# The last dense tile of an early-fusion layer: products ahead of the weights, the gelu kept in the large buffer, the multiplication read from PSUM

### Which function is being tuned?

```python
h = concatenate([patch_embedding(x), txt], axis=1)      # (16, 16 + 128, 128), f32
h = h + taylor_attention(layernorm(h))                   # causal, second order, 8 heads
q = layernorm(h).reshape(-1, 128)                        # the queries of the expert layer
sub = einsum('nhcf,hcef->nhce', q @ Wq.T + bq, keys)     # 8 heads, 2 halves, 128 keys each
# top 8 of each half, then the best 8 of their 64 sums: 64 experts (i*128 + j) for each token
w_down, w_up = w_down_embed[indices], w_up_embed[indices]   # two tables of 16384 x 128
x = einsum('nd,nhkd->nhk', q, w_down)
vals = gelu(x) * softmax(best_s)
out = h + einsum('nhk,nhkd->nd', vals, w_up)
```

### Which lines change?

Only the last dense tile is done otherwise. Its products come first: the first four slices in the last dense step, ahead of the transposes that bring the chosen indices to `scal`, the others behind, through the four banks of `A` instead of the two of `X`. The gelu is written into `gd`, and three gathered quarters stand among the products. Then the weights are built chunk by chunk; VectorE multiplies them from PSUM onto `gd` (`merge`). From the fourth chunk on ScalarE builds the one-hot rows `hot_i` as relu(1 - (i - number)^2), with four squares and a relu, and VectorE builds `hot_w` alone. Two gathered quarters stand in the chunks and the last one between the halves of the sums.

```diff
--- before.py
+++ after.py
@@ -219,6 +219,7 @@
         s_prod_p, s_gelu, s_weighed = sem("s_prod_p"), sem("s_gelu"), sem("s_weighed")
         s_table = [sem(f"s_table{n}") for n in range(WBUF)]
         s_sum_p = sem("s_sum_p")
+        s_merged, s_off, s_hot_i = sem("s_merged"), sem("s_off"), sem("s_hot_i")
         s_gathering, s_searching = sem("s_gathering"), sem("s_searching")
@@ -255,6 +256,13 @@
             return [(tile(i - 1, 0), 0, 0), (tile(i - 1, 0), 0, 1), None]
         LAST = [(tile(GROUPS - 2, 0), 0, q) for q in (2, 3)] + [(tile(GROUPS - 2, 1), 1, q) for q in range(QUARTERS)]
+        FINAL = GROUPS - 1
+        EARLY, HOTS_DVE = 4, HOTS_BUF - 1
+        BEHIND = {5: 3, 11: 4}
         def stored(t):
             n = t // GATHERED
@@ -347,12 +355,23 @@
                 dense(i)
                 for j in range(gathers(i)):
                     gathered(i, j)
-            i = GROUPS - 1
-            stream_down(i, range(WBUF_FREE))
+            i = FINAL
+            for s in range(SLICES):
+                if s >= WBUF:
+                    sp.wait_ge(s_prod_p, i * SLICES + (s - WBUF + 1))
+                else:
+                    sp.wait_ge(s_sum_p, (i - 1) * SLICES + (SLICES - WBUF + s + 1))
+                sp.dma_start(wbuf(s), down_t[s, :, :]).then_inc(s_table[s % WBUF], 16)
             store_dense(i - 1)
-            stream_down(i, range(WBUF_FREE, SLICES))
             store_gathered(tile(i - 1, 0))
-            stream_up(i, range(SLICES))
+            for s in range(SLICES):
+                if s >= WBUF:
+                    sp.wait_ge(s_sum_p, i * SLICES + (s - WBUF + 1))
+                else:
+                    sp.wait_ge(s_prod_p, (i + 1) * SLICES - (WBUF - s - 1))
+                if s == WBUF_FREE:
+                    sp.wait_ge(s_wgt_p, (i + 1) * CHUNKS)
+                sp.dma_start(wbuf(s), up_t[s, :, :]).then_inc(s_table[s % WBUF], 16)
             store_dense(i)
             store_gathered(tile(i - 1, 1))
             sp.wait_ge(s_outd, 16 * GROUPS)
@@ -466,6 +485,26 @@
                         act.wait_ge(s_weighed, i * SLICES + (s - GELU_BUF + 1))
                     nc.scalar.activation(act_x[:, s % GELU_BUF, :], X[:, s % 2, :],
                                          ACT.Gelu_apprx_tanh).then_inc(s_gelu, 1)
+            def gelu_last(i, slices):
+                for s in slices:
+                    act.wait_ge(s_prod_p, i * SLICES + (s + 1))
+                    nc.scalar.activation(gd[:, s * SL * P:(s + 1) * SL * P], A[:, s % 4, :],
+                                         ACT.Gelu_apprx_tanh).then_inc(s_gelu, 1)
+            def hot_rows(i, s):
+                if s == HOTS_BUF - 1:
+                    act.wait_ge(s_prod_p, (i + 1) * SLICES)
+                act.wait_ge(s_wgt_p, i * CHUNKS + (s - HOTS_BUF + 1))
+                for n in range(CP):
+                    ins = nc.scalar.activation(hot_i[:, s % HOTS_BUF, n, :], number[:], ACT.Square, scale=-1.0,
+                                               bias=scal[:, 0, CP * s + n:CP * s + n + 1])
+                ins.then_inc(s_off, 1)
+                act.wait_ge(s_off, s - HOTS_DVE + 1)
+                nc.scalar.activation(hot_i[:, s % HOTS_BUF, :, :], hot_i[:, s % HOTS_BUF, :, :], ACT.Relu, scale=-1.0,
+                                     bias=1.0).then_inc(s_hot_i, 1)
             def project(f, patch=None, b=None, fill=nothing):
@@ -566,13 +605,21 @@
                 for j in range(gathers(i)):
                     gathered_step(i, j)
             i = GROUPS - 1
-            for n, (t, j, q) in enumerate(LAST):
+            for n, (first, end) in enumerate(((0, 8), (8, 16), (16, SLICES))):
+                t, j, q = LAST[n]
                 gelu(t, q)
-                if n < 2:
-                    copy_weights(i, range(n * CHUNKS // 2, (n + 1) * CHUNKS // 2))
-                elif n < 4:
-                    gelu_dense(i, range((n - 2) * SLICES // 2, (n - 1) * SLICES // 2))
+                gelu_last(i, range(first, end))
                 scale_up(t, q)
+            for s in range(CHUNKS):
+                if s + HOTS_DVE < CHUNKS:
+                    hot_rows(i, s + HOTS_DVE)
+                if s in BEHIND:
+                    t, j, q = LAST[BEHIND[s]]
+                    gelu(t, q)
+                    scale_up(t, q)
+            t, j, q = LAST[-1]
+            gelu(t, q)
+            scale_up(t, q)
         @block.vector
         def _(dve):
@@ -688,7 +735,7 @@
                 link(nc.vector.tensor_tensor(dst.rearrange("p (h k) -> p h k", k=K), ex[:],
                                              sm[:].unsqueeze(2).to_broadcast([P, PH, K]), ALU.mult))
-            def one_hots(i, chunks):
+            def one_hots(i, chunks, rows=True):
                 for s in chunks:
                     if s == 0:
@@ -699,7 +746,8 @@
                     buf = s % HOTS_BUF
                     for n in range(CP):
                         i_of, j_of, w_of = (scal[:, a, CP * s + n:CP * s + n + 1] for a in range(3))
-                        nc.vector.tensor_scalar(hot_i[:, buf, n, :], number[:], i_of, None, ALU.is_equal)
+                        if rows:
+                            nc.vector.tensor_scalar(hot_i[:, buf, n, :], number[:], i_of, None, ALU.is_equal)
                         last = nc.vector.tensor_scalar(hot_w[:, buf, n, :], number[:], j_of, w_of, ALU.is_equal,
                                                        ALU.mult)
                     last.then_inc(s_hot, 1)
@@ -712,6 +760,17 @@
                     dve.wait_ge(s_gelu, i * SLICES + (s + 1))
                     part = gd[:, s * SL * P:(s + 1) * SL * P]
                     nc.vector.tensor_tensor(part, part, act_x[:, s % GELU_BUF, :], ALU.mult).then_inc(s_weighed, 1)
+            def merge(i, s):
+                if s == 0:
+                    dve.wait_ge(s_gelu, (i + 1) * SLICES)
+                dve.wait_ge(s_wgt_p, i * CHUNKS + (s + 1))
+                for h in range(2):
+                    part = gd_h[:, :, h, CP * s:CP * s + CP]
+                    last = nc.vector.tensor_tensor(
+                        part, part, A[:, 2 * (s % 2) + h, :].rearrange("p (n j) -> p j n", n=CP), ALU.mult)
+                last.then_inc(s_merged, 1)
             def normalize(f, par, patch=None):
@@ -879,17 +938,27 @@
                 for j in range(gathers(i)):
                     gathered_step(i, j)
             i = GROUPS - 1
-            for n, (t, j, q) in enumerate(LAST):
-                dots(t, j, q)
-                if n == 0:
-                    result_dense(i - 1)
-                if n == 2:
-                    result(t - 1)
-                if n < 2:
-                    one_hots(i, range(n * CHUNKS // 2, (n + 1) * CHUNKS // 2))
-                elif n < 4:
-                    weigh(i, range((n - 2) * SLICES // 2, (n - 1) * SLICES // 2))
-                factors(t, j, q)
+            dots(*LAST[0])
+            result_dense(i - 1)
+            factors(*LAST[0])
+            dots(*LAST[1])
+            one_hots(i, range(HOTS_DVE))
+            factors(*LAST[1])
+            dots(*LAST[2])
+            result(LAST[2][0] - 1)
+            factors(*LAST[2])
+            for s in range(CHUNKS):
+                if s + HOTS_DVE < CHUNKS:
+                    if s == 0:
+                        dve.wait_ge(s_prod_p, (i + 1) * SLICES)
+                    one_hots(i, [s + HOTS_DVE], rows=False)
+                if s - 1 in BEHIND:
+                    factors(*LAST[BEHIND[s - 1]])
+                merge(i, s)
+                if s in BEHIND:
+                    dots(*LAST[BEHIND[s]])
+            dots(*LAST[-1])
+            factors(*LAST[-1])
             result_dense(i)
             result(tile(i - 1, 1))
@@ -973,12 +1042,42 @@
                         last = mm(X[:, s % 2, n * P:(n + 1) * P], w[:, n, :], q2Td[:], start=True, stop=True)
                     last.then_inc(s_prod_p, 1)
+            def products_last(i, slices):
+                for s in slices:
+                    w = table(i, s, 0)
+                    if s >= 4:
+                        pe.wait_ge(s_gelu, i * SLICES + (s - 3))
+                    for n in range(SL):
+                        last = mm(A[:, s % 4, n * P:(n + 1) * P], w[:, n, :], q2Td[:], start=True, stop=True)
+                    last.then_inc(s_prod_p, 1)
+            def weights_last(i, s):
+                pe.wait_ge(s_hot, i * CHUNKS + (s + 1))
+                if s >= HOTS_DVE:
+                    pe.wait_ge(s_hot_i, s - HOTS_DVE + 1)
+                if s >= 2:
+                    pe.wait_ge(s_merged, s - 1)
+                else:
+                    pe.wait_ge(s_gelu, (i + 1) * SLICES)
+                buf = s % HOTS_BUF
+                for n in range(CP):
+                    for h in range(2):
+                        r = slice(h * NK, (h + 1) * NK)
+                        last = mm(A[:, 2 * (s % 2) + h, n * P:(n + 1) * P], hot_i[r, buf, n, :],
```

(27 more changed lines are left out.)

### What does the profiler show before the change?

The page is one execution under the profiler, slowest core; times in us unless marked ns, Lnnn a source line. Parts: engine busy times, 40 slices in busy tenths (PEclk is TensorE's granted clock), DMA queues, the critical chain, the costliest instruction groups (busy, mean ns, idle before and its releaser), DMA issues.

```text
span 1168.7 us, 21297 instructions
## 1 busy us (share of the span) xinstructions
PE 986.3 (84%) x6557; PEld 739.0 (63%) x6557; DVE 898.7 (77%) x4795; ACT 553.7 (47%) x1427; POOL 774.5 (66%) x789
## 2 busy tenths in 40 slices
PE   8887885889976898976798987698987698987999
PEld 6344444677754676763677674567674467774777
DVE  2875989696789697789788679789688969598550
ACT  2103355564354565245556244756344747427570
POOL 1077777777777777757776766776775777775700
PEclk8897888899977899978899979799988889998999
DMA  2033353687743587743577744377753378673764
GB/s 86 3 102 104 102 153 106 211 274 231 225 150 108 171 273 251 242 124 107 154 243 248 241 130 135 106 251 255 231 184 121 104 227 282 217 240 102 250 202 156
DMA packets 98691, 207.48 MB, mean 178 GB/s; under 512 B 19473, under 2 KB 24338, under 8 KB 98578
## 3 DMA queue, kind: packets, MB, share of 16 engines
q0 software_dynamic: 36864, 100.71, 29.2%
q1 hardware_dynamic: 61138, 105.15, 26.9%
q10 hardware_dynamic: 576, 0.26, 0.1%
HBM read 204.87 MB, written 1.18 MB: 176 GB/s over the span
## 4 chain that ended last, share of the span: by engine, by line
PE 60%; DVE 24%; ACT 7%; issue 6%; POOL 3%; DMA 0%; DVEq 0%
PE X L973 16%; PE X L984 15%; PE ACC L939 10%; DVE stage L703 6%; PE A L960 5%; DVE stage L702 5%; PE A L1072 4%; DVE rows L608 3%; POOL rows L408 3%; DVE top_i L637 3%; ACT rows L448 2%; PE B L1048 2%; DVE top L634 1%; PE A L1073 1%; PE X L903 1%
## 5 line engine op out<-in xcount | busy, mean ns | idle before, releaser
L408 POOL DMA_INDIRECT rows<-in_table,idx x768 | 770.7, 1004 | 331.6 <-issue 233.5
L448 ACT ACTIVATE rows<-rows,vals 128x128 f32<-128x128 f32 x768 | 229.5, 391 | 10.9 <-DVE vals L616 10.9
L960 PE MATMUL A<-stage 64*128 64x128 f32 x1536 | 136.0, 336 | 103.9 <-issue 59.5
L973 PE MATMUL X<-q2Td,stage 128*128 128x128 f32 x1536 | 201.4, 293 | 19.2 <-ACT stage L467 19.2
L973 PEld LDWEIGHTS X<-q2Td,stage 128*128 128x128 f32 x1536 | 196.0, 206 | 29.3 <-issue 26.9
L939 PE MATMUL ACC<-rows,ident 128*128 128x512 f32 x384 | 199.0, 659 | 10.5 <-ACT rows L448 10.4
L960 PEld LDWEIGHTS A<-stage 64*128 64x128 f32 x1536 | 120.5, 236 | 120.6 <-issue 72.6
L984 PEld LDWEIGHTS X<-stage,gd 128*128 128x128 f32 x1536 | 174.8, 192 | 5.3 <-issue 5.3
L984 PE MATMUL X<-stage,gd 128*128 128x128 f32 x1536 | 176.8, 275 | 0.0
L714 DVE TENSOR_TENSOR gd<-gd,stage 128x512 f32<-128x512 f32 x192 | 126.0, 690 | 63.4 <-ACT stage L467 62.6
L467 ACT ACTIVATE stage<-X 128x512 f32<-128x512 f32 x192 | 114.0, 596 | 123.6 <-PE X L973 123.6
(11 more groups left out here) (152 smaller groups left out, 881.7 us busy)
## 6 DMA issues: line engine op xcount, KB each, us to landing
stage<-in_down_t SPq DMA_DIRECT2D x192, 256.0 KB, 4.3
stage<-in_up_t SPq DMA_DIRECT2D x192, 256.0 KB, 3.9
rows<-in_table,idx POOLq DMA_INDIRECT x768
h<-in_txt SPq DMA_DIRECT2D x16, 64.0 KB, 2.8
gd<-in_patches SPq DMA_DIRECT2D x1, 768.0 KB
out<-res SPq DMA_DIRECT2D x10, 64.0 KB
gd<-in_wq_ffn SPq DMA_DIRECT2D x1, 512.0 KB, 6.0
gd<-in_keys SPq DMA_DIRECT2D x1, 512.0 KB, 6.4
```

The source lines that it names most:

```text
L408: nc.gpsimd.indirect_dma_start(rows[:, k, :], None, table, bass.IndirectOffsetOnAxis(ap=idx[:, j, k:k + 1], axis=0)).then_inc(s_rows[c], 16)
L448: ins = nc.scalar.activation(up, up, ACT.Copy, scale=vals[:, k:k + 1])
L960: last = mm(A[:, 2 * (s % 2) + h, n * P:(n + 1) * P], hot_i[r, buf, n, :], hot_w[r, buf, n, :], start=True, stop=True)
L973: last = mm(X[:, s % 2, n * P:(n + 1) * P], w[:, n, :], q2Td[:], start=True, stop=True)
```

### How long did it take before?

| what | value |
|---|---|
| time, median of 3 runs | 1171.5 us (1169.68 to 1172.91) |
| profiled execution: time, span | 1170.41 us, 1168.7 us |
| busy over the span: PE, DVE, ACT, POOL | 84%, 77%, 47%, 66% |
| mean of a gelu of 128 x 512 on ACT (L467) | 596 ns |
| mean of a weights copy of 128 x 512 on ACT (L457) | 591 ns |
| 1055 to 1070 us: DVE busy, granted clock of PE | 15.00 of 15 us, 0.89 |
| 1085 to 1100 us: DMA share, rate | 0.96, 334 GB/s |
| 1130 to 1145 us: PE busy, DVE busy | 15.00 us, 1.95 us |

### Did it help?

The kernel needs nearly the same time, 0.34% more.

The changed kernel takes 1175.14 us (median of 9 runs, 1173.43 to 1179.09) against 1171.59 us (median of 9, 1169.68 to 1172.91): the ratio is 1.0034, with a 95% interval of 1.0024 to 1.0044. The prediction was 1168.5 us; the measured time lies inside its range of 1160 to 1179 us, but on the slower side of the kernel before. The profiled execution has a span of 1174.8 us against 1168.7.

The account below looks back on a forecast made before the run. Products to about 1079 us, chunks from 1085 bound by VectorE's 42 us plus 3 us of waiting, sums from 1130 taking 32 + 1 + 3 us: span 1166 to 1167 us. Predicted time 1168.5 us, range 1160 to 1179.

Parts of the forecast that it names:

- The start of the chunks: Last dense tile: products end about 1079 us, third quarter is scaled and added, building of the weights' chunks starts near 1085.
- price of the early slices: Ahead of the index transposes: four slices at 0.95 us each delay them to about 1044, the other 28 start near 1046.
- the third quarter: Between products and chunks: the gathered quarter is scaled in four blocks of 1.28 us and added, reckoned at 6 us.
- 42 us of VectorE's work: In the chunks: 13.5 us of `hot_w`, 22.1 of merging and 6.4 of dots for two quarters.
- 3 us of mutual waiting: In the chunks: VectorE and ScalarE wait on each other at the two gathered quarters, put at 3 us.
- 1 us for a lowered clock: At the last sums: 1 us added to their 32 us for a lowered clock.
- The end: After the chunks: two halves of sums and a gathered sum 32 us, lowered clock 1, result and store 3.
- The other side: ScalarE's chunks and quarters run serially, products wait for DMA; sums start near 1140, time 1178 us; slower chance 0.32.

### Why was the prediction wrong?

**The outcome and its cause.** The change costs 3.6 us, and the main cause is the four early slices of products ahead of the transposes that bring the chosen indices. With them put behind the transposes, that edit alone, the kernel took 1170.36 us, ratio 0.9993 to the kernel before, so they cost about 4.8 us and explain why the time lies above the kernel before. What should have been the gain is lost to a second wait, VectorE's 10.1 us of idle time among the chunks of weights. With the early slices moved and TensorE's clock held by idle work among the chunks, the kernel took 1166.93 us, ratio 0.9963 (0.9949 to 0.9977). That is close to the 1168.5 us forecast for the change itself, but not by the terms of the forecast.

**The start of the chunks: right idea, short by 4.8 us.** The prediction let the early slices delay the transposes only by their own time, to about 1044 us, put the fifth slice near 1046 and the chunks from 1085, with the sums of the dense tile before (the old sums) ending at 1040.33 us as they had. That price of the early slices is the step that failed. The old sums ended at 1039.65 and the transposes came at 1044.71, 1.4 us later behind them than reckoned; the early slices waited 0.7 us for their tables. From the transposes to the fifth slice it went 1.3 us over the 2 us allowed: ScalarE first copies the indices (0.6 us), loads the gelu's table (1.28), takes a gathered gelu (0.22) and only then the dense one (0.61), so the fifth slice began at 1048.01. Before, that table load lay in the shadow of VectorE's one-hots (TensorE waited for those until 1043.50 us, and the load ended at 1042.63); the change put it on the path, and the prediction does not name it. The Trainium skill, "ScalarE: Activation LUTs", section "What ACT_TABLE_LOAD costs", gives about 1283 ns for the load; the trace's 1.28 us agrees. The eight slices that follow took 9.88 us in place of the 7.6 reckoned, at a granted clock of 0.77 over 1040 to 1055 us; the other twenty gave 1.1 us of that back. The rest, some 1 us, is the third quarter (6.5 us in place of 6) and the rounding of the sum (1046 + 26.6 + 6.9 is 1079.5, not 1079). From the end of the old sums to the chunks that makes 49.5 us, not 44.7. This is the longest such front among the five profiled kernels with the early slices. The other four had 46.9 to 47.3 us, still 2.2 to 2.6 over what was reckoned, and in one of them the eight slices took 7.38 us at a granted clock of 1.00. The two kernels without the early slices had 42.7 and 43.9.

**The chunks: the work was sized a little high, the wait far too low.** The prediction had 42 us of VectorE's work and 3 us of mutual waiting at the two gathered quarters, 45 in all. The stretch took 1139.36 - 1089.10 = 50.3 us: VectorE was busy for 39.0 us of it (two merges take 1.19 to 1.30 us, reckoned at 1.38) and idle for 11.3, of which 1.2 before the first merge and 3.53 + 1.06 + 5.48 = 10.1 later. The second step that failed is the sentence that the two engines "wait on each other at the quarters, which I put at 3 us". The 3 us came from no row, and the sentence named ScalarE and VectorE and left out TensorE. The gathered sum of a quarter stands in TensorE's order ahead of the weights of the next chunk, and VectorE wants a new chunk every 2.2 us (1.19 of merging and 1.03 of `hot_w`).

**It took two removals to see both waits.** With the two gathered sums moved out of the chunks the stretch fell only from 50.3 to 47.5 us. With ScalarE's one-hot rows of the two chunks behind the quarters given to VectorE alone, it stayed at 50.1. With both it was 43.1. So ScalarE, scaling a quarter and then building the rows, is a second wait close behind TensorE's; an expectation that moving the sums would give back all 10 us fell. In the changed kernel ScalarE's rows end 2.4 us ahead of the gathered sums. The kernels with moved sums took 1183.02 and 1175.98 us, since the sums then lengthen the end by 7 to 9 us.

**The clock: left out where it mattered.** The prediction allowed 1 us for a lowered clock, at the last sums. Those lost nothing: both halves took 14.3 us. It fell among the chunks instead. While VectorE took 16 dots, TensorE stood idle for 4.5 us, and the next chunk of weights took 2.08 us in place of 1.12 and the gathered sum 5.64 in place of 3.44. The granted clock over the 9 us from 1109 to 1118 was 0.68, a mean between its two levels of 1.2 and 2.4 GHz. With small products of ones among the chunks the granted clock was 1.00 and the same sum took 3.63 us; the stretch fell to 45.7, and VectorE's 10.1 us of idle time to 5.4. The Trainium skill, "TensorE: Matmul & The Clock Gate", section "What's actually happening", says that the array runs at half rate unless recent activity releases it; these rows agree.

**The end: right.** The last sums, a gathered sum and the store were put at 36 us and took 35.4.

**The other side was named with another cause.** The slower case had ScalarE's chunks and quarters run one after the other, and products waiting for tables and gathers. The first took part in it: ScalarE's rows behind the scaled quarters are the wait next to TensorE's. The second was not what held the products: with the early slices moved, TensorE was busy for 12.64 of the 13 us of the first twelve slices, at 376 GB/s of DMA, more than the 334 GB/s that the profile before showed at a DMA share of 0.96. Together, the misses are 4.8 us at the start and 5.3 in the chunks, less 0.6 at the end and 0.7 by which the old sums ended earlier: from the 1166.0 us of span that the terms gave to 1174.8.

### What carries over to other kernels?

When a bottleneck engine is fed by two others, write down for each other task that stands in their order what the bottleneck will ask of them next, and how soon: a 3.4 us sum is free on an idle TensorE only if nothing behind it is needed within that time. Before work is put ahead of a short step that starts a chain (a transpose, an index copy), follow that chain to its first heavy instruction, table loads included. And after one wait is taken away, look at the end times of all that the next instruction needs, for here a second wait ended only 2.4 us before the first.

### What did the runs show that had not been expected?

Idle work paid for itself: with 68 products of ones among the chunks (3 or 16 ahead of each) the kernel without early slices went from 1170.36 to 1166.93 us, though nothing reads them.

The same instructions took very different times by the clock alone: in the changed kernel the gathered sum of eight products took 3.44 us in three places and 5.64 and 5.66 in two others, where the granted clock was 0.68 and 0.71; with the clock held it took 3.63 there.

A merge that reads one operand from PSUM with a stride was no dearer than one from SBUF: one took 679 ns on average, against 692 ns for each of the multiplications of the same size that the kernel had from SBUF before.

The seven profiled kernels, from the change on, differ by several us in when the old sums end (1038.2 to 1042.9 us), though the edits that tell them apart come later, so stages must be compared by their lengths, not by their times on the clock of the trace.
